# A seat for every job: one place per engine in the 44 positions of a batch, and value products in two runs

## The chip, the core and the metric

The kernel runs on one core of a Trainium2 chip. The metric is the device time of one execution in microseconds. TensorE (PE), VectorE (DVE), ScalarE (ACT), GpSimd (POOL) and the DMA-issuing engine SyncE (SP) each take their instructions in program order and meet only through semaphores.

## The reference

One transformer layer on X of 4 batches, 512 tokens and width 128 (16 heads of 8), in fp32:

```python
x = x + attention(layernorm(x))      # q, k, v projections, rope on q and k, causal softmax, W_o
x = x + ffn(layernorm(x))            # silu(x @ gate.T) * (x @ up.T) @ down.T, hidden 384, int weights / 127
```

## The kernel before

Each batch's 16 heads are worked in four groups of four heads (`g` 0 to 3), and each group in eleven positions (`p` 0 to 10): 44 positions a batch. Batch 0 (`first`) is written out, batches 1 and 2 are two turns of a hardware loop, batch 3 (`last`) is written out again. A group is run in three steps that overlap:

- Natural scores of the *next* group. At each position PE writes one step `nat_step` into one of three banks in turn, and DVE takes row maxima from it (`row_max`). `nat_step` of position p waits until the bank's reader three positions back is done. After the eleventh row maximum, POOL splits the maxima into three bf16 parts (`split_max`, four small instructions), PE transposes them (`max_T`, at position 2), ACT copies them out (mT, `ACT_AT` "max") and SP sends them by DMA into the extra rows of `qx` (`max_rows`).
- Transposed scores of the group itself. `st_step` i = 0 to 3 stand at positions 7 to 10, i = 4 to 9 at positions 0 to 5 of the next group. ACT exponentiates each (`exp_step`, the same places) out of two banks, so `st_step` i waits for exponential i - 2. POOL zeroes what is above the diagonal (`causal` 0, 1, 2, needing exponentials 4, 8 and 10).
- Value products. `pv_step` for four key blocks, 32 matmuls in fp32, stands at position 8 of the next group (`PV_AT`), in the order of key blocks 0, 1, 3, 2. Blocks 0 and 1 take three quarters of the columns. The first needs `causal` 0, the second and third `causal` 1, the last `causal` 2.

Everything else is a job with a place. The tables `PE_AT`, `DVE_AT` and `ACT_AT` give per group the position after whose `nat_step`, `row_max` or before whose `exp_step` a job is issued; `POOL_ORDER` gives POOL's jobs per group in order, without positions. In group 0 the rotated q and k of the next batch are projected (q, q_swap, k, k_swap), and DVE multiplies each by cosine or sine (`rotate`). Each of q and k is then split into three bf16 parts by a chain across POOL and ACT: part0 (POOL adds the two products, `split_rot` stage 0), a cast on ACT (q0 or k0), part1 (POOL subtracts), a second cast (q1 or k1), part2 (POOL subtracts). q's parts stand on POOL in group 0 and k's in group 1. SP stores q's parts to DRAM after `max_rows` of group 1 and k's after `max_rows` of group 2, and loads them back per heads; the first natural scores of the next batch, at group 3 position 0, wait for heads 0 to 7 of both.

The other jobs belong to the batch before: the outputs are turned and divided by DVE (turn0, norm0 for two groups, turn1, norm1 for the other two, then "back"), `w_o` on PE (group 1), `add_x`, spread, means on DVE, root2 (the inverse root) on POOL, centre0 and centre1 on DVE, `xn2_T` on PE, gate, up and down products on PE with tanh on ACT and two multiplications on DVE per chunk, and `add_y`. They share two banks: misc0 (max_T, q_swap, k_swap, w_o, gate) and misc1 (q, k, xn2_T, up, down). In batch 0 POOL also normalises the inputs of batches 2 and 3 (`centre1`), ahead of its jobs of groups 1 and 2.

Of the kernel before, what the change touches and what calls it, by code (L numbers as in the profile page):

```python
# [12 lines left out]
G = H // UH  # L13
# [40 lines left out]
PV_AT = 8  # L54
# [4 lines left out]
def turned_at(p):  # L59

    if p >= ST_AT:
# [22 lines left out]
def layer_kernel(nc, X_d, w_proj_d, w_ffn_d, ident_d, const_d, out_d):  # L84
    F32, BF16, I32 = mybir.dt.float32, mybir.dt.bfloat16, mybir.dt.int32
# [8 lines left out]
    with ctx:  # L94
# [95 lines left out]
        def _(pe):  # L190
# [106 lines left out]
            def body(b, first, last):  # L297
                for g in range(G):
                    u, at = b * G + g, PE_AT[g]
                    for p in range(POS):  # L300
# [30 lines left out]
                        if not last and g == 0:  # L331
                            if p == at["q"]:
# [3 lines left out]
                            if p == at["q_swap"]:  # L336
                                pe.wait_ge(mtc_done, u + 1)
                                project(b + 1, 1)
                            if p == at["k"]:
                                pe.wait_ge(rot_done, 4 * (b + 1) + 1)  # L340
                                project(b + 1, 2)
                            if p == at["k_swap"]:
                                pe.wait_ge(rot_done, 4 * (b + 1) + 2)
                                project(b + 1, 3)
                        if g == 1 and not first:
                            if p == at["w_o"]:
                                pe.wait_ge(mtc_done, u + 1)
                                w_o(b - 1)
                        if g == 2 and not first:
                            if p == at["xn2_T"]:  # L350
                                xn2_T(b - 1)
                            if p == at["gate0"]:
# [3 lines left out]
                            if p == at["up0"]:  # L356
                                gate_up(b - 1, 0, 1)
                            if p == at["gate1"]:
                                pe.wait_ge(gated_done, NC * (b - 1) + 1)
                                gate_up(b - 1, 1, 0)  # L360
                            if p == at["up1"]:
                                pe.wait_ge(h_done, NC * (b - 1) + 1)
                                gate_up(b - 1, 1, 1)
                            if p == at["gate2"]:
                                pe.wait_ge(gated_done, NC * (b - 1) + 2)
                                gate_up(b - 1, 2, 0)
                        if g == 3 and not first:
                            if p == at["up2"]:
                                pe.wait_ge(h_done, NC * (b - 1) + 2)
                                gate_up(b - 1, 2, 1)  # L370
                            for i in range(NB):
                                if p == at[f"down{i}"]:
                                    down(b - 1, i)
                        if g >= 2 and first:
                            if p == 4:
                                xn_T(g)
                            if p == 6:
# [9 lines left out]
                        if p == PV_AT and not (first and g == 0):  # L387
                            for kb in PV_ORDER:
# [89 lines left out]
        def _(dve):  # L478
# [57 lines left out]
            def rotate(b, n):  # L536

                dve.wait_ge(proj_done, 4 * b + n + 1)
# [68 lines left out]
            def body(b, first, last):  # L607
                for g in range(G):
                    u, at = b * G + g, DVE_AT[g]
                    for p in range(POS):  # L610
# [10 lines left out]
                        if g == 0:  # L621
                            if not first and p == at["turn1"]:
                                turn_pair(b - 1, 1)
                            for n, name in enumerate(("q", "q_swap", "k", "k_swap")):
                                if not last and p == at[name]:
                                    rotate(b + 1, n)
                        if g == 1 and not first:
                            if p == at["norm1"]:
                                normalise(b - 1, 1)
                            if p == at["back"]:  # L630
                                turn_back(ALL, 2 * b)
                            if p == at["add_x"]:
                                add_x(b - 1)
                            if p == at["spread"]:
                                spread2(b - 1)
                            if p == at["means"]:
                                means2(b - 1)
                            for half in range(2):
                                if p == at[f"centre{half}"]:
                                    centre2(b - 1, half)  # L640
                        for c in range(NC):
                            if not first and f"gate{c}" in at:
                                if p == at[f"gate{c}"]:
                                    hidden_gate(b - 1, c)
                                if p == at[f"up{c}"]:
                                    hidden_up(b - 1, c)
                        if g == 2 and p == at["turn0"]:
                            turn_pair(b, 0)
                        if g == 3:
                            if p == at["add_y"] and not first:  # L650
                                add_y(b - 1)
                            if p == at["norm0"]:
                                normalise(b, 0)
# [93 lines left out]
        def _(act):  # L747
# [51 lines left out]
            def body(b, first, last):  # L799
                for g in range(G):  # L800
                    u, at = b * G + g, ACT_AT[g]
                    for p in range(POS):
                        if p == at["max"]:
                            max_rows(u, b, g)
                        if g == 1 and p == at["values"]:
                            lay_values(b, first)
                        for n in range(2):
                            if g == 0 and not last and p == at[f"q{n}"]:
                                cast(b + 1, 0, n)
                            if g == 1 and not last and p == at[f"k{n}"]:  # L810
                                cast(b + 1, 1, n)
                        if g == 2 and not first and p == at["xn2_T"]:
                            xn2_T(b - 1)
                        for c in range(NC):
                            if not first and at.get(f"tanh{c}") == p:
                                tanh(b - 1, c)
                        if g >= 2 and first and p == 5:
                            xn_T(g)
                        if g >= 2 and first and p == 7:
# [61 lines left out]
        def _(pool):  # L881
# [62 lines left out]
            def body(b, first, last):  # L944
                for g in range(G):
# [6 lines left out]
                    for job in POOL_ORDER[g]:  # L952
                        if job == "root2" and not first:
                            root2(b - 1)
                        if job.startswith("part") and not last:
                            split_rot(b + 1, g, int(job[-1]))
# [185 lines left out]
```

## Time and profile before

| | us |
|---|---|
| time, median of 3 (lowest, highest) | 268.27 (267.87, 268.46) |
| profiled execution, its own time | 268.24 |
| its span, first to last instruction | 266.4 |
| PE busy in the span | 213.5 (80%) |
| DVE / ACT / POOL busy | 170.1 / 121.8 / 110.4 |

The batches begin on PE, with position 0 of group 0, at 32.5 us (batch 0), 88.8, 142.6 and 195.8; the last scores end near 248 and a tail follows. The mean granted TensorE clock is 0.949 of full speed; at full speed it is 2.4 GHz, in the low stretches 1.2 GHz.

### The profile page before, as it was taken

To read this page: it belongs to the slowest core of one execution; us is meant where nothing else is said; L and a number is where in the kernel's file an instruction comes from. 1 tells how busy PE (TensorE), PEld (TensorE's weight loads), DVE (VectorE), ACT (ScalarE), POOL (GpSimd) and SP (SyncE) were. 2 spreads that over 40 slices of the span, in tenths; PEclk is the share of its full clock that TensorE was granted. 3 is DMA by queue.
4 is the path that set the end of the run, shared out by engine and by line. 5 is a ranking of instruction groups with operands and counts; after the bars stand their busy time and mean duration, and the time that the engine had idled before them with its cause. 6 is when DMAs were issued, how large, how long until landed. Compare 5 with 4: busy or idle time off the path is not lost.

```text
span 266.4 us, 4847 instructions
## 1 busy us (share of the span) xinstructions
PE 213.5 (80%) x1534; PEld 113.9 (43%) x1534; DVE 170.1 (64%) x357; ACT 121.8 (46%) x247; POOL 110.4 (41%) x207
## 2 busy tenths in 40 slices
PE   7467886088949996978999978689988887998795
PEld 2222433035526442543474435334744543462365
DVE  1744999036446679575776796757765996630664
ACT  4016316065527555454364555543644745377031
POOL 7894025964522265552222655522222343042210
PEclk9995999759979999799999999999999999999889
DMA  6704740030632020306422203064222000001001
GB/s 183 227 0 101 195 64 0 0 120 2 184 61 64 2 63 2 121 2 183 60 52 55 63 0 120 0 185 57 52 50 65 2 1 4 0 4 39 0 0 42
DMA packets 16787, 16.16 MB, mean 61 GB/s; under 512 B 1889, under 2 KB 15425, under 8 KB 16769
## 3 DMA queue, kind: packets, MB, share of 16 engines
q1 hardware_dynamic: 16769, 15.93, 23.4%
q8 instruction: 10, 0.16, 0.3%
q14 instruction: 8, 0.07, 0.1%
HBM read 8.59 MB, written 6.95 MB: 58 GB/s over the span
## 4 chain that ended last, share of the span: by engine, by line
PE 48%; DVE 13%; POOL 13%; issue 11%; DMA 6%; ACT 6%; SPq 1%; POOLq 1%; ACTq 0%; DVEq 0%
PE o L232 11%; PE st L218 8%; PE misc L284 6%; PE nat L205 6%; DVE m_row L485 5%; PE nat L200 3%; ACT pT L753 3%; PE misc L292 3%; PE misc L259 3%; POOL xn L940 2%; POOL rstd L931 2%; DMA k_scr<-parts 2%; DMA kx<-k_scr 2%; DMA qx<-mT 2%; POOL rest L918 1%
## 5 line engine op out<-in xcount | busy, mean ns | idle before, releaser
L485 DVE TENSOR_REDUCE m_row<-nat 128x1 f32<-128x512 f32 (+3 forms) x176 | 106.7, 635 | 59.4 <-PE nat L205 58.8
L753 ACT ACTIVATE pT<-st 128x512 f32<-128x512 f32 x160 | 91.4, 593 | 74.4 <-PE st L218 73.0
L218 PE MATMUL st<-qx,kx 128*128 128x512 bf16 (+3 forms) x256 | 63.1, 311 | 12.3 <-ACT pT L753 10.9
L205 PE MATMUL nat<-kx,qx 128*128 128x512 bf16 (+3 forms) x256 | 64.8, 309 | 0.0
L908 POOL TENSOR_SCALAR_AFFINE_SELECT pT<-pT 128x512 f32<-128x512 f32 (+1 forms) x80 | 42.3, 551 | 47.6 <-ACT pT L753 47.6
L200 PE MATMUL nat<-mask,ident 128*128 128x128 bf16 (+2 forms) x176 | 44.2, 251 | 7.8 <-DMA kx<-k_scr 3.8
L232 PE MATMUL o<-pT,v_aug 128*32 128x256 f32 (+3 forms) x512 | 38.6, 443 | 0.0
L218 PEld LDWEIGHTS st<-qx,kx 128*128 128x128 bf16 x256 | 22.7, 100 | 35.3 <-ACT pT L753 20.2
L894 POOL CAST m_pad<-m_row 128x16 bf16<-128x16 f32 x16 | 3.7, 229 | 69.8 <-DVE m_row L485 44.2
L200 PEld LDWEIGHTS nat<-mask,ident 128*128 128x128 bf16 x176 | 17.7, 100 | 29.6 <-issue 12.9
L205 PEld LDWEIGHTS nat<-kx,qx 128*128 128x128 bf16 x256 | 24.4, 100 | 10.3 <-issue 2.2
L776 ACT ACTIVATE parts<-rest 128x512 bf16<-128x512 f32 x16 | 10.0, 629 | 39.2 <-POOL rest L918 20.9
L232 PEld LDWEIGHTS o<-pT,v_aug 128*32 128x32 f32 x512 | 14.4, 111 | 22.0 <-issue 19.4
L284 PE MATMUL misc<-xn2T,w_ffn 128*128 128x512 f32 x36 | 19.2, 615 | 4.6 <-DVE gated L592 3.1
L259 PE MATMUL misc<-xnT,w_proj 128*128 128x512 f32 (+1 forms) x32 | 16.8, 616 | 3.6 <-DVE rot L541 1.7
L541 DVE TENSOR_TENSOR rot<-misc,const 128x512 f32<-128x512 f32 x16 | 10.7, 676 | 0.2 <-PE misc L259 0.2
L550 DVE STREAM_TRANSPOSE o_tok<-o 128x512 f32<-128x512 f32 (+1 forms) x9 | 5.7, 644 | 7.7 <-PE o L232 7.7
L918 POOL TENSOR_TENSOR rest<-rot 128x512 f32<-128x512 f32 x6 | 7.6, 1267 | 6.8 <-DVE rot L541 6.8
L248 PE MATMUL misc<-ident,xn 128*128 128x128 f32 x28 | 4.5, 283 | 7.3 <-DVE xn L507 5.5
L292 PE MATMUL misc<-w_ffn,hT 128*128 128x128 f32 x72 | 10.1, 278 | 0.0
L940 POOL TENSOR_SCALAR xn<-x_sb,mean_var,rstd 128x128 f32<-128x128 f32 x12 | 9.7, 817 | 0.2
L394 PE MATMUL nat<-minus 128*128 128x512 bf16 x22 | 8.4, 561 | 1.4 <-POOL minus L963 1.4
(98 smaller groups left out, 208.8 us busy)
## 6 DMA issues: line engine op xcount, KB each, us to landing
qx<-q_scr SPq DMA_DIRECT2D x9, 192.0 KB
kx<-k_scr SPq DMA_DIRECT2D x9, 192.0 KB
q_scr<-parts SPq DMA_DIRECT2D x3, 384.0 KB, 2.4
k_scr<-parts SPq DMA_DIRECT2D x3, 384.0 KB, 2.6
qx<-q_scr SPq DMA_DIRECT2D x3, 384.0 KB
kx<-k_scr SPq DMA_DIRECT2D x3, 384.0 KB
x_sb<-in_x SPq DMA_DIRECT2D x1, 768.0 KB, 8.1
q_scr<-parts SPq DMA_DIRECT2D x3, 256.0 KB, 2.5
```

What stands on the lines that cost most here:

```text
L200: pe.matmul(o3[:, :, P * j:w], ident16[:, :], mask16[:, :].unsqueeze(1).broadcast_to([P, n, P]) if n > 1 else mask16[:, :].unsqueeze(1), s ...
L205: mm = pe.matmul(o3[:, a, :], qx[:, h, P * j:P * j + P], kx[:, h, 0:w], start=False, stop=True, skip_group_check=True)
L218: mm = pe.matmul(st_b[ST_SEQ[g * NS + i]][:, c:c + T - P * kb], kx[:, h, P * kb:P * kb + P], qx[:, h, P * kb:T], start=True, stop=True)
L232: mm = pe.matmul(o_b[32 * a:32 * a + 32, P * kb:T], v_aug[:, kb, UH * g + a, :], pT[:, g % 2, n, c:c + T - P * kb], start=(g % 2 == 0 and ...
L259: pe.matmul(m_b[PROJ_BANK[n]][:, :], w_proj[:, n, :], xnT[:, b, :], start=True, stop=True).then_inc(proj_done, 1)
L284: pe.matmul(m_b[n][:, :], w_ffn[:, n, P * c:P * c + P], xn2T[:, :], start=True, stop=True).then_inc(gu_done, 1)
L292: mm = pe.matmul(m_b[1][:, P * i:P * i + P], hT[:, c, P * i:P * i + P], w_ffn[:, 2, P * c:P * c + P], start=(c == 0), stop=(c == NC - 1))
L485: dve.reduce_max(m_row[:, g % 2, NB * a0 + j:NB * (a0 + n - 1) + j + 1:NB], nat_b[NAT_SEQ[g * NN + i]][:, 0:n * w].rearrange("p (a k) -> p ...
L541: dve.tensor_tensor(rot[:, n, :], m_b[PROJ_BANK[n]][:, :], cos if n % 2 == 0 else sin, ALU.mult).then_inc(rot_done, 1)
L753: act.activation(pT[:, g % 2, i, 0:w], st_b[ST_SEQ[g * NS + i]][:, 0:w], ACT.Exp, scale=SCALE).then_inc(exp_done, 1)
L908: pool.affine_select(out=v, in_=v, compare_op=ALU.is_ge, fill=0.0, base=0, pattern=[[0, hi - lo], [1, P]], channel_multiplier=-1).then_inc ...
L940: last = pool.tensor_scalar(xn[:, i, :], x_sb[:, i, :], mean_var[:, i, 0:1], rstd[:, i:i + 1], ALU.subtract, ALU.mult)
```

## The change

Every job gets one place (group, position) for each engine. The tables become one each:

```diff
-PV_AT = 8
+PV_RUNS = {7: (0, 1), 9: (3, 2)}
-PE_AT = [{"q": 0, "q_swap": 4, "k": 6, "k_swap": 10},
-         {"w_o": 4},
-         {"xn2_T": 1, "gate0": 4, "up0": 5, "gate1": 7, "up1": 9, "gate2": 10},
-         {"up2": 0, "down0": 4, "down1": 5, "down2": 6, "down3": 7}]
-DVE_AT = [{"q": 1, "q_swap": 5, "k": 7, "turn1": 10, "k_swap": 10},
-          {"norm1": 0, "back": 1, "add_x": 5, "spread": 6, "means": 7, "centre0": 9, "centre1": 10},
-          {"gate0": 6, "up0": 6, "gate1": 8, "up1": 9, "turn0": 10},
-          {"gate2": 0, "up2": 1, "add_y": 8, "norm0": 9}]
-POOL_ORDER = [["causal0", "causal1", "part0", "causal2", "part1", "max", "part2"],
-              ["causal0", "part0", "causal1", "causal2", "part1", "part2", "root2", "max"],
+PE_AT = {"q": (0, 0), "q_swap": (0, 4), "k": (0, 6), "k_swap": (0, 10), "w_o": (1, 4), "xn2_T": (2, 2), "gate0":
+         (2, 4), "up0": (2, 6), "gate1": (2, 8), "up1": (2, 8), "gate2": (3, 0), "up2": (3, 1), "down0": (3, 4),
+         "down1": (3, 5), "down2": (3, 5), "down3": (3, 8), "xn_T": 0, "v": 6}
+DVE_AT = {"q": (0, 0), "q_swap": (0, 5), "k": (0, 6), "turn1": (0, 9), "k_swap": (0, 10), "norm1": (1, 0),
+          "back": (1, 1), "add_x": (1, 5), "spread": (1, 6), "means": (1, 7), "centre0": (1, 10), "centre1": (1,
+          10), "gate0": (2, 5), "up0": (2, 5), "gate1": (2, 5), "up1": (2, 8), "turn0": (2, 10), "gate2": (3,
+          0), "up2": (3, 1), "add_y": (3, 5), "norm0": (3, 7)}
+POOL_ORDER = [["causal0", "causal1", "causal2", "q_sum", "q_rest", "q_last", "max"],
+              ["causal0", "causal1", "causal2", "k_sum", "k_rest", "root2", "max", "k_last"],
               ["causal0", "causal1", "causal2", "max"],
               ["causal0", "causal1", "causal2", "max"]]
-ACT_AT = [{"max": 3, "q0": 7, "q1": 9},
-          {"max": 3, "values": 1, "k0": 2, "k1": 6},
-          {"max": 3, "xn2_T": 2, "tanh0": 5, "tanh1": 8},
-          {"max": 3, "tanh2": 0}]
+ACT_AT = {"max": 2, "q0": (0, 8), "q1": (0, 10), "values": (0, 9), "k0": (1, 8), "k1": (1, 10), "xn2_T": (2, 2),
+          "tanh0": (2, 4), "tanh1": (2, 6), "tanh2": (3, 0), "xn_T": 4, "v": 6}
...
-                        if p == PV_AT and not (first and g == 0):
-                            for kb in PV_ORDER:
+                        if p in PV_RUNS and not (first and g == 0):
+                            for kb in PV_RUNS[p]:
```

q_sum, q_rest and q_last (and k's) are the former part0, part1 and part2. In batch 0, `xn_T` of batches 2 and 3 moves on PE from position 4 to 0 of groups 2 and 3, and its copy on ACT from 5 to 4. The waits of every job and all arithmetic stay as they are; the order of the four projections, for which the new `PROJ_TURN` is written, comes out as before. The tail behind the last batch is not touched.

## Rows read from the trace of the kernel before

**Rows 1.** Timeline, batch 0: start, duration, engine, work [idle before, releaser]

```profile
48.03 3.14 POOL L940 TENSOR_SCALAR xn<-x_sb,mean_var,rstd 128x128 f32<-128x128 f32 x4
...
51.74 1.26 POOL L918 TENSOR_TENSOR rest<-rot 128x512 f32<-128x512 f32 x1
...
53.04 0.63 ACT L776 ACTIVATE parts<-rest 128x512 bf16<-128x512 f32 x1 [8.00 <-POOL rest L918]
...
54.05 0.26 ACT L757 ACTIVATE mT<-misc 48x128 bf16<-48x128 bf16 x1
...
54.21 0.60 PE L218 MATMUL st<-qx,kx 128*128 128x256 bf16 x2 [8.09 <-ACT pT L753]
...
56.64 0.61 PE L218 MATMUL st<-qx,kx 128*128 128x512 bf16 x1
...
67.03 1.63 SPq L1010 DMA_DIRECT2D k_scr<-parts  x3
...
77.49 0.29 PE L200 MATMUL nat<-mask,ident 128*128 128x128 bf16 x1 [3.76 <-DMA kx<-k_scr]
```

**Rows 2.** Timeline, batch 2: where PE's weight loads waited

```profile
143.50 0.30 PEld L259 LDWEIGHTS misc<-xnT,w_proj 128*128 128x128 f32 x2 [0.80 <-issue]
...
157.43 0.11 PEld L218 LDWEIGHTS st<-qx,kx 128*128 128x128 bf16 x2 [0.56 <-ACT pT L753]
...
158.34 0.10 PEld L200 LDWEIGHTS nat<-mask,ident 128*128 128x128 bf16 x1 [0.80 <-DVE m_row L485]
...
160.77 0.97 PEld L274 LDWEIGHTS misc<-w_proj,oT 128*128 128x128 f32 x8 [2.32 <-ACT mT L757]
...
170.47 0.42 PEld L248 LDWEIGHTS misc<-ident,xn 128*128 128x128 f32 x4 [2.44 <-DVE xn L507]
...
173.15 0.30 PEld L284 LDWEIGHTS misc<-xn2T,w_ffn 128*128 128x128 f32 x2 [0.78 <-ACT mT L757]
...
177.25 0.30 PEld L284 LDWEIGHTS misc<-xn2T,w_ffn 128*128 128x128 f32 x2 [1.31 <-DVE gated L592]
...
178.21 0.38 PE L218 MATMUL st<-qx,kx 128*128 128x512 bf16 x1
```

**Rows 3.** Timeline, batch 2: durations for the new chains

```profile
155.03 0.20 POOL L894 CAST m_pad<-m_row 128x16 bf16<-128x16 f32 x1 [1.84 <-DVE m_row L485]
...
156.07 0.22 POOL L900 TENSOR_TENSOR m_pad<-m_rest,m_pad 128x16 bf16<-128x16 f32 x1
...
156.18 0.71 ACT L788 ACTIVATE v_aug<-v_nat 128x256 f32 x2
...
163.40 0.77 POOL L908 TENSOR_SCALAR_AFFINE_SELECT pT<-pT 128x256 f32<-128x256 f32 x2 [0.84 <-ACT pT L753]
...
166.11 1.16 POOL L924 TENSOR_TENSOR parts<-rest,parts 128x512 bf16<-128x512 f32 x1 [0.81 <-ACT parts L776]
...
167.63 1.05 POOL L931 TENSOR_TENSOR rstd<-rstd,power 128x4 f32<-128x4 f32 x1
...
181.35 0.10 PEld L200 LDWEIGHTS nat<-mask,ident 128*128 128x128 bf16 x1 [0.41 <-issue]
...
185.03 0.59 ACT L797 ACTIVATE th<-misc 128x512 f32<-128x512 f32 x1
...
190.11 0.56 DVE L485 TENSOR_REDUCE m_row<-nat 128x1 f32<-128x384 f32 x1 [0.44 <-PE nat L205]
...
192.82 0.68 DVE L605 TENSOR_TENSOR x<-misc,x 128x512 f32<-128x512 f32 x1
```

**Rows 4.** Windows (us; busy PE, PEld, DVE, ACT, POOL; clock, DMA): loop turns, W_o

```profile
88.77:142.60 53.83, 47.60 (x361) 25.86 (x360) 39.02 (x77) 27.50 (x55) 22.19 (x44) 0.97 0.26 67
142.60:195.82 53.22, 46.16 (x362) 25.14 (x360) 39.00 (x77) 27.40 (x55) 22.20 (x44) 1.00 0.27 66
...
106.89:111.50 4.61, 4.61 (x24) 2.99 (x24) 2.46 (x8) 1.62 (x3) 2.54 (x5) 0.63 0.47 173
160.78:163.94 3.16, 3.10 (x23) 2.26 (x23) 1.53 (x3) 1.51 (x3) 1.76 (x4) 1.00 0.43 162
```

More of the change, by code:

```diff
@@ L298, in body @@
                 for g in range(G):
-                    u, at = b * G + g, PE_AT[g]
+                    u = b * G + g
                     for p in range(POS):
@@ L330, in body @@
                             max_T(u)
-                        if not last and g == 0:
-                            if p == at["q"]:
+                        if not last:
+                            if (g, p) == PE_AT["q"]:
                                 if not first:
@@ L536, in rotate @@
             def rotate(b, n):
-                dve.wait_ge(proj_done, 4 * b + n + 1)
+                turn = n if isinstance(b, int) and b == 0 else PROJ_TURN.index(n)
+                dve.wait_ge(proj_done, 4 * b + turn + 1)
                 if n % 2 == 0 and not (isinstance(b, int) and b == 0):
@@ L620, in body @@
                                               ALU.mult).then_inc(const_done, 1)
-                        if g == 0:
-                            if not first and p == at["turn1"]:
-                                turn_pair(b - 1, 1)
[L624 to L628, printed above, removed]
+                        for n, name in enumerate(("q", "q_swap", "k", "k_swap")):
+                            if not last and (g, p) == DVE_AT[name]:
+                                rotate(b + 1, n)
@@ L629, in body @@
+                        if not first:
+                            if (g, p) == DVE_AT["turn1"]:
+                                turn_pair(b - 1, 1)
+                            if (g, p) == DVE_AT["norm1"]:
                                 normalise(b - 1, 1)
-                            if p == at["back"]:
+                            if (g, p) == DVE_AT["back"]:
                                 turn_back(ALL, 2 * b)
-                            if p == at["add_x"]:
+                            if (g, p) == DVE_AT["add_x"]:
@@ L633, in body @@
                                 add_x(b - 1)
-                            if p == at["spread"]:
+                            if (g, p) == DVE_AT["spread"]:
                                 spread2(b - 1)
-                            if p == at["means"]:
+                            if (g, p) == DVE_AT["means"]:
                                 means2(b - 1)
                             for half in range(2):
-                                if p == at[f"centre{half}"]:
+                                if (g, p) == DVE_AT[f"centre{half}"]:
@@ L640, in body @@
                                     centre2(b - 1, half)
                         for c in range(NC):
-                            if not first and f"gate{c}" in at:
-                                if p == at[f"gate{c}"]:
+                            if not first:
+                                if (g, p) == DVE_AT[f"gate{c}"]:
                                     hidden_gate(b - 1, c)
-                                if p == at[f"up{c}"]:
+                                if (g, p) == DVE_AT[f"up{c}"]:
@@ L646, in body @@
                                     hidden_up(b - 1, c)
-                        if g == 2 and p == at["turn0"]:
+                        if (g, p) == DVE_AT["turn0"]:
                             turn_pair(b, 0)
[L649 to L653, printed above, removed]
+                        if (g, p) == DVE_AT["add_y"] and not first:
+                            add_y(b - 1)
@@ L655, in rotated @@
+                        if (g, p) == DVE_AT["norm0"]:
+                            normalise(b, 0)
             def rotated(w):
@@ L954, in body @@
                             root2(b - 1)
-                        if job.startswith("part") and not last:
-                            split_rot(b + 1, g, int(job[-1]))
+                        if job[2:] in STAGES and not last:
+                            split_rot(b + 1, "qk".index(job[0]), STAGES.index(job[2:]))
                         if job.startswith("causal") and not (first and g == 0):
```

54 lines of the change are left out of this document (27 added, 27 removed).

## Prediction

> **What bounds the kernel now.** I read the page's busy shares first: PE leads, DVE is second, and no engine is full. So the question is where PE waits, and it is read from the timelines of the four batches with PE's idle gaps and what released them. Three kinds show. In batch 0 there are two large ones: PE idles 8.09 us before 54.21, because ACT sits 8.00 us in front of the first cast of k with the exponentials queued behind it, and PE idles 3.76 us before 77.49 for the load of K of the next batch [rows 1]. In each loop batch there are seven smaller ones, all visible as waits of the weight loader: 0.80 (q for the divided outputs of the batch before), 0.56 (a score step for an exponential), 0.80 (a natural score for a row maximum), 2.32 (W_o for mT), 2.44 (xn2_T), 0.78 (gate for mT) and 1.31 (gate1 for the first gated chunk), together 9.0 us [rows 2]. I count by the weight loader, because the matmuls' own gaps leave out the drain of the one before. The windows show batches of 53.83 and 53.22 us; only the first has a granted clock below full, and it falls right behind the W_o wait: from W_o to the value products it takes 4.61 us at 0.63 of the clock, against 3.16 at full clock in the next turn [rows 4]. So a wait costs its own length, and once in two turns some 1.45 us more, of which the batch keeps 0.61.
>
> **Batch 0, group 1: the casts of k move from positions 2 and 6 to 8 and 10.** The removed wait is ACT's. Old chain on POOL: the inputs of batch 2 are normalised until 51.17 (48.03 + 3.14), causal0, then part0 of k until 53.00, then the cast, and only then the last exponentials of group 0 and mT at 54.05 [rows 1]. New: ACT meets no cast before position 8, so mT follows max_T at position 2. POOL's maxima, though, now stand behind q_last. Cast q1 waits behind the copy of the values (0.71) and an exponential; I put q_last's end at 44.1 and the end of the four small instructions, 1.26 in all (155.03 to 156.29 [rows 3]), at 45.3, so mT is at 45.7, 8.3 us earlier. Score step 0 comes 2.6 us behind the start of mT, the time of SP's send (54.05 to 56.64 [rows 1]): at 48.3. What is late next is POOL: with the same work ahead of it the normalising ends near 50.5, causal0, causal1 and causal2 near 53.2, k_sum 54.5, cast 55.2, k_rest 56.4, maxima 57.6, and k_last behind them 58.8. The value products wait for causal0 until 51.2 and, split in two, are through by 54.7 (full clock) or 57.6 (half clock). mT of group 2 then comes at 58.3, and SP, which must send it first (0.75), stores K at 59.1; at half clock, where the row maxima come last, at 62. Now it does so at 67.03. I take 60. From there to the first scores of batch 1 took 10.46 us (67.03 to 77.49 [rows 1]) and these transfers don't change: 70.5 instead of 77.49. PE itself would be there by 66.7, so the load still ends the wait. **Gain 7.0 us; bounds 5 and 8.** Moving the casts later costs nothing here as long as k_last beats mT of group 2 to SP: by these numbers it is 0.3 us behind SP's send, which covers it.
>
> **A loop batch: what goes.** W_o's 2.32 goes: ACT in front of cast k0 was what held mT, as in batch 0; then W_o needs only the turned outputs, which are there as early as now. The 0.80 for q goes because norm0 moves from (3,9) to (3,7), the 0.56 and the 0.80 of group 1 because the copy of the values leaves (1,1) and turn1 leaves (0,10). Gate's 0.78 goes with mT one place earlier. xn2_T's 2.44 and gate1's 1.31 are replaced by the following. All 9.0 are counted as removed.
>
> **What comes.** Hand-overs between engines are taken as 0.1 us, behind PE as 0.2.
> (a) max_T of group 1 waits for maxima that now stand behind q_last. Chain from the end of the second value run, at position 9: values 0.71, exponential 0.59, cast 0.63, q_last 1.16, four small instructions 1.26 [rows 1, 3], hand-overs 0.5: 4.8 us. PE's own work meanwhile: k_swap 0.96 (as gate1, 177.25 to 178.21 [rows 2]), and by columns at 2.4 GHz three score steps of 512, 0.64, and natural steps 10, 0, 1, 2 of 1024 and three times 640, 1.23: 2.9 with a tenth lost. Idle 1.9.
> (b) max_T and xn2_T of group 2 wait behind k_sum, cast, k_rest, root2. From score step 9 of group 1: two exponentials 1.2, causal2 0.77, k_sum 1.26, cast 0.63, k_rest 1.16, root2 1.05 behind a small instruction of some 0.3, maxima 1.26 [rows 1, 3], hand-overs 0.6: 8.2 us. PE's own work meanwhile: eight natural steps 2.3 and six score steps 1.3 by columns, value products 2.4 (178.21 to 181.35 [rows 2, 3] less two score steps and a natural one), and 0.5 for a second run and for score step 0, whose maxima arrive 0.3 late: 6.5. Idle 1.7. k_last behind the maxima saves 1.16 here.
> (c) gate1 of DVE stands at (2,5), but PE issues its product at (2,8). DVE then holds row maxima 6, 7 and 8 back; PE may run on to natural step 8 (three banks) and stops at step 9. From the end of gate1: 0.2, tanh 0.59, product 0.68, row maximum 0.56, hand-overs 0.1 [rows 3]: 2.1; up1 and a score step cover 1.15. Idle 0.95. tanh1 at (2,6) likewise holds exponential 0, but that is done before the row maximum is.
> (d) add_y at (3,5) waits for down3 at (3,8): 0.2, 0.68, 0.56, 0.1 [rows 3], covered by one score step: idle 1.2.
> (e) The second run of value products. The trace has one run per group; behind it the weight loader waits 0.41 [rows 3], and that is the upper bound for each of four more; the lower is nothing. I take 0.15, as PE issues on within a tenth on either side: 0.6 a batch.
> (f) Waits too short for my list, and those of tanh2 and gate2 moved to (3,0), whose chain ends just before max_T of group 3: 1.0, between 0 and 2.
> Sum 7.3, against 9.0: **gain 1.7 a batch, 3.4 for two; bounds -1 and 3 each.** Batch 1 also keeps the 0.6 that its low clock cost, if W_o no longer waits. SP's queue: k's store stands behind the send of mT as before, and its load has over 3 us to spare in the loop, so cast k1 and k_last at the end of group 1 cost nothing there; without that spare they would cost what they are late.
> The clock: short idles come oftener now, at (a) to (d), each shorter than the 2.32. In a sentence by itself: the Trainium skill (TensorE: Matmul & The Clock Gate, A second HAM failure mode) tells of a kernel in which frequent short idles between groups of matmuls made the clock swing between its levels. Here 2.32 and 2.44 us brought it down once in four such waits of the two turns [rows 2, 4], so I charge nothing, and make it a rival.
>
> **Batch 3.** No projections and no splits, so (a) and (b) shrink to the value copy and the maxima. mT one place earlier removes a wait of score step 0 and of gate; both halves of centre behind row maximum 10 bring the maxima 0.5 earlier, while xn2_T then follows max_T; (c) stays, (d) doesn't hold PE since no row maxima follow. I take a gain of 1.8, between 0 and 2.7. The tail is the same.
>
> **Sum.** Against the profiled execution's own 268.24 us (span 266.4 and 1.8 around it; the median of three is 268.27): 7.0 + 3.4 + 0.6 + 1.8 = 12.8, so **255.4 us**. With every term near its poorer bound, 5 + 0 + 0 + 0.5, it is 262.7; near the better, 8 + 2 x 2.5 + 0.6 + 2.5, it is 252.1.
>
> **Rivals.**
> 1. The loop gives nothing back: (a) to (d) eat the 9.0, because DVE and POOL now wait ahead of PE. For it speaks that four jobs stand before their producers; against it that most of each chain is covered. 268.24 - 7.0 - 1 = 260.
> 2. Batch 0 gains less: PE's idle until 51.2 drops the clock, and POOL, with k_sum behind all three causals, makes K late by more than I think, so that the store gains 3 instead of 7. Then 259.4 with the loop's gain, 263 without.
> 3. Slower: the clock. Each new idle of about 1 us or more, (a) to (d) in two batches and in batch 3, and those of batch 0, is followed by a stretch at 1.2 GHz at the price of 1.45 us of rows 4. There are some 13 such places; from nine of them on the 12.8 are gone, and all 13 give 255.4 + 18.9 = 274. By the rule of the skill's page above this would happen; by the one full-clock turn, with seven idles, it doesn't.
> 4. The change does not do what it says: K's load ends the wait at 77.5 as before because the transfers, not their start, set it. Against it: the store's issue follows SP's send of mT directly. 262.5 at best, 266 if the loop gives little.
>
> **Chances.** Forecast 0.58; rival 1 0.18; rival 2 0.10; rival 3 0.05; rival 4 0.05; the good end or better 0.04. The range goes from 251.0 to 263.0. A measurement of this kernel can tell about 0.2% (0.5 us) from no change: faster 0.91, same 0.03, slower 0.06.
>
> **What would show it.** In the trace after: no wait of ACT before cast k0 in group 1 of batch 0 that holds mT, mT near 45.7, K's first store near 60 and the first scores of batch 1 near 70.5. In the loop: W_o without a wait for mT; new waits of the weight loader at max_T of groups 1 and 2, and at natural step 9 of groups 2 and 3 behind row maxima; batches of about 51.5. The prediction is wrong if K's store stays past 64, if the loop's windows show a clock below full with batches over 53, or if the idles at (c) and (d) are above 2 us.

## The result, and the profile after

The changed kernel takes 250.68 us (median of four runs, 249.16 to 252.51), against 268.37 for the kernel before, run beside it on the same chip: 0.934 of it, 95% interval 0.927 to 0.941. The profiled execution took 250.44 us with a span of 248.6, so 17.8 us of span are gone; its mean granted clock is 0.979. PE's busy share and granted clock in the page of after (tenths, 40 slices):

```profile
PE   7556797798599988897989978989879999898595
PEclk9997999799979999999999999999999999999999
```

The clock row dips three times, before batch 0, in its group 1 (near 46 us) and near 71 us, and is full from there on. The windows of the loop turns and of batch 3 up to its last value products (columns as in [rows 4]) read:

```profile
79.25:130.24 50.99, 45.09 (x354) 24.32 (x360) 37.76 (x75) 27.91 (x54) 22.19 (x44) 1.00 0.29 70
130.24:181.09 50.85, 45.29 (x354) 24.36 (x360) 37.89 (x76) 28.12 (x54) 22.19 (x44) 1.00 0.28 69
181.09:228.12 47.03, 41.68 (x332) 21.30 (x336) 29.99 (x62) 28.71 (x56) 16.09 (x40) 1.00 0.07 16
```

| from PE's first natural step of group 0 | before | after | |
|---|---|---|---|
| start of batch 0 (32.71 by the timeline; the 32.5 given above is 0.2 early) | 32.7 | 31.7 | -1.0 |
| batch 0 | 56.1 | 47.5 | -8.5 |
| batch 1 | 53.8 | 51.0 | -2.8 |
| batch 2 | 53.2 | 50.9 | -2.4 |
| batch 3, to its last value products | 49.7 | 47.0 | -2.7 |
| tail | 20.8 | 20.5 | -0.3 |

In batch 0, ACT's copy of the values of batches 2 and 3 moved too, from position 7 to 6, which the list of the change leaves out.

The largest part lies in batch 0. Its timeline after answers [rows 1]:

```profile
41.24 1.15 POOL L923 TENSOR_TENSOR parts<-rest,parts 128x512 bf16<-128x512 f32 x1 [0.94 <-ACT parts L775]
...
44.02 0.27 ACT L756 ACTIVATE mT<-misc 48x128 bf16<-48x128 bf16 x1 [1.29 <-PE misc L246]
...
45.65 3.13 POOL L939 TENSOR_SCALAR xn<-x_sb,mean_var,rstd 128x128 f32<-128x128 f32 x4
...
51.24 1.27 POOL L917 TENSOR_TENSOR rest<-rot 128x512 f32<-128x512 f32 x1
...
52.54 0.63 ACT L775 ACTIVATE parts<-rest 128x512 bf16<-128x512 f32 x1 [4.08 <-POOL rest L917]
...
56.53 0.26 ACT L756 ACTIVATE mT<-misc 48x128 bf16<-48x128 bf16 x1
...
57.59 2.08 SPq L1009 DMA_DIRECT2D k_scr<-parts  x3
...
67.98 0.29 PE L202 MATMUL nat<-mask,ident 128*128 128x128 bf16 x1 [2.69 <-DMA kx<-k_scr]
```

ACT still waits 4.08 us for k_sum, but mT of group 1 is now ahead of that wait, at 44.02 instead of 54.05. From there all else follows: SP's store of K at 57.59 instead of 67.03, the first scores of batch 1 at 67.98 instead of 77.49. The load still ends PE's wait, and the way from store to scores is as long as it was (10.39, 10.46 before).

In the loop, the weight loader's waits of 0.5 us and more in batch 1 answer [rows 2]; q and W_o have none any more. The row behind them is PE's own for the step of 116.65: what it waits for there is the load of K.

```profile
87.14 0.10 PEld L202 LDWEIGHTS nat<-mask,ident 128*128 128x128 bf16 x1 [0.62 <-DVE m_row L485]
...
93.93 0.10 PEld L246 LDWEIGHTS misc<-ident,m_pad 128*128 128x128 bf16 x1 [1.93 <-issue]
...
98.94 0.10 PEld L202 LDWEIGHTS nat<-mask,ident 128*128 128x128 bf16 x1 [0.62 <-issue]
...
102.70 0.11 PEld L220 LDWEIGHTS st<-qx,kx 128*128 128x128 bf16 x2 [0.52 <-ACT pT L752]
...
104.32 0.10 PEld L246 LDWEIGHTS misc<-ident,m_pad 128*128 128x128 bf16 x1 [1.29 <-issue]
...
110.74 0.10 PEld L202 LDWEIGHTS nat<-mask,ident 128*128 128x128 bf16 x1 [0.62 <-issue]
...
113.98 0.10 PEld L202 LDWEIGHTS nat<-mask,ident 128*128 128x128 bf16 x1 [1.51 <-DVE m_row L485]
...
116.65 0.10 PEld L202 LDWEIGHTS nat<-mask,ident 128*128 128x128 bf16 x1 [0.73 <-DVE m_row L485]
...
125.71 0.10 PEld L202 LDWEIGHTS nat<-mask,ident 128*128 128x128 bf16 x1 [0.62 <-issue]
...
128.13 0.10 PEld L202 LDWEIGHTS nat<-mask,ident 128*128 128x128 bf16 x1 [1.42 <-DVE m_row L485]
```

```profile
116.66 0.23 PE L202 MATMUL nat<-mask,ident 128*128 128x128 bf16 x1 [0.62 <-DMA kx<-k_scr]
```

### The profile page after: what moved, and what is told of

Same layout as the page of the kernel before. It is cut to its first block, busy times and chain, and to the rows that moved or that the text cites. A ratio compares the mean times of both kernels' runs of the same rounds, so it can differ in the third digit from the quotient of the medians.

```text
span 248.6 us, 4820 instructions
## 1 busy us (share of the span) xinstructions
PE 206.9 (83%) x1508; PEld 110.2 (44%) x1534; DVE 167.5 (67%) x357; ACT 123.1 (50%) x247; POOL 110.1 (44%) x207
## 4 chain that ended last, share of the span: by engine, by line
PE 49%; DVE 12%; POOL 12%; issue 9%; DMA 9%; ACT 5%; SPq 2%; POOLq 0%; ACTq 0%; DVEq 0%
PE o L234 12%; PE nat L207 8%; PE st L220 8%; DMA kx<-k_scr 5%; DVE m_row L485 5%; PE nat L202 5%; PE misc L286 4%; PE misc L294 3%; PE misc L261 2%; POOL xn L939 2%; ACT pT L752 2%; DMA k_scr<-parts 2%; POOL rstd L930 2%; POOL qx L962 1%; DVE stats L492 1%
## 5 line engine op out<-in xcount | busy, mean ns | idle before, releaser
L485 DVE TENSOR_REDUCE m_row<-nat 128x1 f32<-128x512 f32 (+3 forms) x176 | 103.8, 632 | 26.8 <-PE nat L207 25.4
L752 ACT ACTIVATE pT<-st 128x512 f32<-128x512 f32 x160 | 89.9, 593 | 50.7 <-PE st L220 38.1
L207 PE MATMUL nat<-kx,qx 128*128 128x384 bf16 (+3 forms) x252 | 62.4, 304 | 0.0
L220 PE MATMUL st<-qx,kx 128*128 128x384 bf16 (+3 forms) x236 | 54.6, 300 | 3.4 <-ACT pT L752 2.1
L234 PE MATMUL o<-pT,v_aug 128*32 128x256 f32 (+3 forms) x512 | 40.9, 438 | 4.0 <-POOL pT L907 2.8
L220 PEld LDWEIGHTS st<-qx,kx 128*128 128x128 bf16 x256 | 22.7, 100 | 24.8 <-ACT pT L752 11.5
L893 POOL CAST m_pad<-m_row 128x16 bf16<-128x16 f32 x16 | 4.0, 252 | 57.6 <-DVE m_row L485 30.3
L234 PEld LDWEIGHTS o<-pT,v_aug 128*32 128x32 f32 x512 | 12.8, 109 | 22.8 <-issue 14.3
L593 DVE SCALAR_TENSOR_TENSOR gated<-th,misc 128x512 f32<-128x512 f32 x9 | 6.2, 684 | 11.1 <-ACT th L796 11.1
L796 ACT ACTIVATE th<-misc 128x512 f32<-128x512 f32 x9 | 5.4, 597 | 13.5 <-PE misc L286 13.5
L606 DVE TENSOR_TENSOR x<-misc,x 128x512 f32<-128x512 f32 x3 | 2.1, 692 | 14.2 <-PE misc L294 14.2
L246 PE MATMUL misc<-ident,m_pad 128*128 128x128 bf16 x16 | 3.5, 221 | 7.8 <-POOL m_pad L899 7.6
```

The source lines that it names most:

```text
L207: mm = pe.matmul(o3[:, a, :], qx[:, h, P * j:P * j + P], kx[:, h, 0:w], start=False, stop=True, skip_group_check=True)
L220: mm = pe.matmul(st_b[ST_SEQ[g * NS + i]][:, c:c + T - P * kb], kx[:, h, P * kb:P * kb + P], qx[:, h, P * kb:T], start=True, stop=True)
L234: mm = pe.matmul(o_b[32 * a:32 * a + 32, P * kb:T], v_aug[:, kb, UH * g + a, :], pT[:, g % 2, n, c:c + T - P * kb], start=(g % 2 == 0 and ...
L485: dve.reduce_max(m_row[:, g % 2, NB * a0 + j:NB * (a0 + n - 1) + j + 1:NB], nat_b[NAT_SEQ[g * NN + i]][:, 0:n * w].rearrange("p (a k) -> p ...
L752: act.activation(pT[:, g % 2, i, 0:w], st_b[ST_SEQ[g * NS + i]][:, 0:w], ACT.Exp, scale=SCALE).then_inc(exp_done, 1)
```

## Experiments

Each kernel is read through one view of one profiled execution: the starts of the sixteen mT copies on ACT's timeline, whose differences are the lengths of the groups (batch 0: the four from the first mT on; batch 3: the last three). A group of batch 2 runs from mT of group 0 to that of group 1, and so on. The time is the median of all executions. us:

| kernel | time | of before (95%) | batch 0 | 1 | batch 2 by groups | 3 |
|---|---|---|---|---|---|---|
| before | 268.37 | | 58.0 | 53.9 | 14.0 + 12.4 + 14.8 + 12.0 = 53.2 | 36.1 |
| after | 250.68 | 0.934 (0.927, 0.941) | 48.1 | 51.1 | 12.6 + 10.4 + 15.0 + 12.8 = 50.9 | 33.9 |
| e1 casts of k alone | 257.90 | 0.964 (0.956, 0.972) | 52.2 | 52.4 | 11.2 + 13.4 + 14.8 + 12.0 = 51.5 | 36.0 |
| e2 casts undone | 264.91 | 0.987 (0.979, 0.995) | 53.4 | 55.6 | 15.2 + 12.1 + 15.0 + 12.8 = 55.1 | 33.8 |
| e3 one run | 243.95 | 0.912 (0.905, 0.918) | 47.1 | 48.5 | 11.8 + 10.4 + 15.1 + 11.2 = 48.5 | 32.6 |
| e4 three waits | 248.63 | 0.926 (0.921, 0.932) | 50.1 | 49.4 | 10.9 + 11.9 + 14.8 + 11.5 = 49.1 | 32.9 |
| e5 q_last late | 252.23 | 0.944 (0.938, 0.949) | 50.4 | 50.6 | 11.0 + 11.9 + 15.0 + 12.8 = 50.8 | 33.9 |
| e10 split alone | 268.43 | 1.002 (0.998, 1.007) | 57.6 | 54.2 | 14.2 + 12.5 + 15.0 + 12.0 = 53.8 | 36.4 |
| e12 mT later | 256.78 | 0.967 (0.962, 0.972) | 49.0 | 52.9 | 13.0 + 11.6 + 15.2 + 13.0 = 52.8 | 35.2 |
| e14 xn2_T first | 254.27 | 0.957 (0.951, 0.963) | 49.4 | 53.2 | 12.7 + 11.9 + 14.6 + 12.8 = 52.1 | 34.0 |
| e16 values late | 249.71 | 0.937 (0.932, 0.942) | 49.5 | 50.7 | 11.4 + 11.0 + 15.0 + 12.8 = 50.3 | 33.9 |
| e8 one run, gate1 | 243.30 | 0.910 (0.904, 0.916) | 45.8 | 48.6 | 11.8 + 10.4 + 14.6 + 11.2 = 48.1 | 32.6 |
| e11 and q_last in the loop | 245.20 | 0.917 (0.911, 0.923) | 47.5 | 49.5 | 11.0 + 12.1 + 14.9 + 11.2 = 49.2 | 32.7 |
| e17 e8, load split | 237.39 | 0.892 (0.888, 0.897) | 43.5 | 47.1 | 11.8 + 10.4 + 13.8 + 11.2 = 47.3 | 32.7 |

Times of one kernel spread by about 1% to either side (the kernel before beside the experiments: 264.4 to 270.7), so differences of parts are read from the groups. The edits below show only the entries that change.

**e1 and e2: the casts of k.** e1 is the kernel before with

```diff
-["causal0", "part0", "causal1", "causal2", "part1", "part2", "root2", "max"]
+["causal0", "causal1", "causal2", "part0", "part1", "root2", "max", "part2"]
-"k0": 2, "k1": 6
+"k0": 8, "k1": 10
```

> The kernel before with one part of the change alone: the casts of k go from positions 2 and 6 of group 1 to 8 and 10, and POOL takes part0 and part1 of k behind the three causals and part2 behind the maxima. Theory 1 (the casts of k in front of the exponentials were what held mT, in batch 0 and, through mT, W_o and the gate in every loop batch): batch 0 shortens by about 8 us, from 56.1 to about 48, W_o's wait of 2.32 us is gone in the loop, and what xn2_T waits for stays; each loop batch gains 1 to 1.5 us; 257 us, between 255.5 and 260. Rival (the gain of the change comes from the split value runs and the other new places): 266 to 268 us with batch 0 near 56.

Measured 257.90, the time of the theory. Batch 0 shortens by 5.8 and not by 8: its first group loses 8.1 (19.4 to 11.3), but the next, which has a stretch at the low clock, is 2.5 longer. In batch 2 the group behind mT of group 0 is 2.7 us shorter, as W_o's wait says (0.57 of it stays), but the next is 1.1 longer: 1.7 in all. e2 puts the same two places back into the changed kernel (`"k0": (1, 1), "k1": (1, 6)`, POOL in the old order).

> The changed kernel with the same part undone: casts of k at positions 1 and 6 of group 1 (in the table of the changed kernel the place before the exponential that the old table's 2 stood at, with the copy of the values gone from there), POOL's order of group 1 with k_sum behind causal0 and k_rest, k_last ahead of the maxima. Theory 1: batch 0 is back near 56 us (plus 8), and the loop batches lose some 2 us each: 262 to 263 us. Rival (the other parts gain by themselves): 253 us or less.

Measured 264.91, some 2 us beyond the theory: 5.3 us come back in batch 0 and over 4 in each loop turn, so more of it lies in the loop than the theory had. The casts are the main cause, 14 of the 17.7 us counted from this side and 10.5 from the other: the parts of the change are not additive.

**e3 and e10: the split value products.** e3 is the changed kernel with

```diff
-PV_RUNS = {7: (0, 1), 9: (3, 2)}
+PV_RUNS = {8: (0, 1, 3, 2)}
```

> The changed kernel with the value products in one run of four key blocks at position 8, as before, all else as changed. Theory 1 (a run costs a hand-over of the weight loader, 0.4 to 0.6 us each, and the second one buys nothing): 1 run less per group, 15 groups at 0.15 to 0.25 us: 247 to 249 us. Rival (the split shortens the stretch in which PE writes no scores, so that ACT and DVE, which read them, are fed earlier; a part of what the loop gained more than forecast): slower, 252 to 255 us.

Measured 243.95: the split costs 6.7 us, two to three times what the theory of this run put on it. Where, in batch 2: 0.8 from group 0 to 1, none from there to group 3, and 1.6 from group 3 to the next batch. There the wait for `add_y` at natural step 9, 1.42 us in the rows of after, is gone. The likely reason: one run at position 8 keeps PE at work while DVE catches up, and with two runs 16 of the 32 matmuls stand behind the step that waits. e10 makes the split alone, in the kernel before.

> The kernel before with the value products in two runs, at positions 7 and 9, and nothing else changed. Theory (a second run costs PE 0.46 us in every group, as the weight loads' starts show it between the changed kernel and the one with one run, in place of the 0.15 us of the forecast): 15 groups, plus 5 to 7 us: 273 to 275 us. By the forecast's 0.15: 270.4 us. Rival (the waits that the kernel before has in groups 1 and 2 absorb it): 268 to 270 us.

Measured 268.43, no change that can be told: the rival's time. By groups the split costs 0.2, 0.1, 0.2 and 0.0, which is 0.6 in batch 2. That is no price of a second run by itself: other waits shrink beside it, as the rival says. xn2_T's, 2.44 in [rows 2], is down to 0.94, and q's from 0.80 to 0.55:

```profile
170.45 0.42 PEld L248 LDWEIGHTS misc<-ident,xn 128*128 128x128 f32 x4 [0.94 <-DVE xn L507]
```

So the split costs 0.6 us a batch in the kernel before and 2.4 in the changed one, 1.6 of them in the stretch with `add_y`'s wait.

**e4 and e5: the new waits.** e4 moves three places of the changed kernel:

```diff
-"gate1": (2, 5)   "tanh1": (2, 6)   "add_y": (3, 5), "norm0": (3, 7)   "q_last", "max"
+"gate1": (2, 8)   "tanh1": (2, 8)   "add_y": (3, 8), "norm0": (3, 8)   "max", "q_last"
```

> The changed kernel with its three largest new waits taken away by places: q_last on POOL behind the maxima of group 0 (so that max_T of group 1 waits 1.93 us less), gate1 on DVE and tanh1 on ACT at (2,8), where PE issues the product (1.51 us), and add_y and norm0 of DVE at (3,8), where PE issues down3 (1.42 us). Theory 1 (each wait stands on PE's path and costs its length): 4.8 us in each loop batch, 1.5 in batch 3, less what the jobs behind then wait for; 241 to 245 us. Rival (the loop is bound by DVE's and ACT's work per position, and idles only move): 248 to 251 us.

Measured 248.63, the rival's time, with 4.86 us of waits in a batch aimed at and 1.8 gained: 1.3 of it is `add_y`'s (12.8 to 11.5), and 0.3 is gate1's. q_last's 1.93 us only move: group 0 to 1 is 1.7 shorter, 1 to 2 is 1.5 longer. e5 moves q_last alone.

> The changed kernel with q_last behind the maxima on POOL in group 0 and nothing else: one of the three places of the run e4_three_waits by itself. There batch 0 was 2.0 us longer than in the changed kernel, and in the loop the wait of max_T (1.93 us) went while DVE's division took 1.19 us beside q_last instead of 0.44 and two new waits of the weight loader stood behind it (1.19 and 0.57). Theory (q_last ahead of the maxima, which the forecast booked as a cost only, is worth more in batch 0 than it costs in the loop, because the normalising on POOL starts behind it): batch 0 plus 2, each loop batch minus 0.2 to 0.6, 251 to 252.5 us. Rival (the two turns of the loop get the 1.93 back each): 248 to 249.5 us.

Measured 252.23, as the theory had it: -1.6, +1.5 in the loop, and batch 0 2.3 longer (a part of that at a low clock, see below). The timelines of e4 (POOL, DVE, then the weight loader) show why it moves:

```profile
94.67 1.15 POOL L923 TENSOR_TENSOR parts<-rest,parts 128x512 bf16<-128x512 f32 x1
...
94.91 1.19 DVE L561 TENSOR_TENSOR o_nat<-o_tok,denom 128x256 f32<-128x256 f32 x1
...
96.75 0.10 PEld L202 LDWEIGHTS nat<-mask,ident 128*128 128x128 bf16 x1 [1.19 <-DVE m_row L485]
...
97.44 0.97 PEld L276 LDWEIGHTS misc<-w_proj,oT 128*128 128x128 f32 x8 [0.57 <-issue]
```

The division of the outputs starts while q_last runs on POOL and takes 1.19 us. In the changed kernel q_last is all but done by then, and the division takes 0.44 (the second row is POOL's first small copy of the maxima):

```profile
92.27 0.44 DVE L561 TENSOR_TENSOR o_nat<-o_tok,denom 128x256 f32<-128x256 f32 x1
92.38 0.39 POOL L893 CAST m_pad<-m_row 128x16 bf16<-128x16 f32 x1
```

In e4 row maximum and the turned outputs behind the division are late, and a natural step and W_o wait for those (1.19 and 0.57).

**e12, e14, e16: three small places.** Each puts one of them back in the changed kernel: mT (ACT "max" from 2 to 3), xn2_T and centre0 (PE (2,2) to (2,1), DVE (1,10) to (1,9)), the copy of the values (ACT (0,9) to (1,1)).

> The changed kernel with mT (the copy of the transposed maxima on ACT) back at position 3 of every group, one exponential later. From the start of mT of group 1 to that of group 2 a loop batch took 12.36 us before, 10.40 in the changed kernel and 13.43 with the casts of k alone, so something beside the casts shortens that stretch. Theory A (it is mT, whose place decides when SP can send the maxima and when W_o or the gate find their bank free): 0.5 to 1 us in each of 15 groups where ACT is the late one, about 1.5 us a loop batch, 253 to 256 us. Rival (mT is not what the next job waits for): 250 to 251 us.

> The changed kernel with xn2_T on PE back at position 1 of group 2, ahead of max_T, and centre0 on DVE back at (1,9). Theory B (ahead of max_T, xn2_T waits for DVE's two centre jobs and POOL's root2 as it did before, 2.44 us, and with it the maxima): group 1 to group 2 of the loop goes from 10.40 back to 11.5 to 12.4 us, 1 to 2 us a batch in batches 1 to 3, 253 to 256 us. Rival (the maxima on POOL are late in any case, by k_rest and root2 ahead of them, and the order of the two transposes changes nothing): 250 to 251 us.

> The changed kernel with ACT's copy of the values back at (1,1). Theory C (at (1,1) it holds an exponential and a score step back, 0.56 and 0.80 us of waits in the kernel before; at (0,9) it makes cast q1 and with it q_last and max_T later, part of the 1.93 us): the two about cancel in the loop, 0 to plus 0.7 us a batch, and in batch 0 an earlier q_last gains 0.5: 250 to 252 us. Rival (the values' place is the rest of the loop's gain): plus 1 to 1.5 us a loop batch, 252.5 to 254 us.

Measured 256.78, 254.27 and 249.71. The place of mT is worth 0.9, 1.8, 1.9 and 1.3 us in the four batches, 5.9 together, a little beyond theory A. The rows show, for batch 1 of e12, max_T's weight load, ACT's exponential and mT, and the wait that is back at the gate; then mT of the changed kernel:

```profile
93.75 0.10 PEld L246 LDWEIGHTS misc<-ident,m_pad 128*128 128x128 bf16 x1 [1.94 <-issue]
...
94.32 0.60 ACT L752 ACTIVATE pT<-st 128x512 f32<-128x512 f32 x1 [1.81 <-PE st L220]
94.82 0.26 ACT L756 ACTIVATE mT<-misc 48x128 bf16<-48x128 bf16 x1
...
106.70 0.30 PEld L286 LDWEIGHTS misc<-xn2T,w_ffn 128*128 128x128 f32 x2 [0.68 <-ACT mT L756]
```

```profile
94.22 0.27 ACT L756 ACTIVATE mT<-misc 48x128 bf16<-48x128 bf16 x1 [1.51 <-PE misc L246]
```

At position 3, mT stands behind an exponential which itself waits 1.81 us for the score step that PE issues behind max_T. So mT comes 1.07 us after max_T's weight load (93.75), and in the changed kernel 0.29 us after it (93.93 to 94.22). In e14 the old wait of [rows 2] is back as theory B says, in the loop (group 1 to 2 from 10.4 to 11.9):

```profile
104.92 0.42 PEld L250 LDWEIGHTS misc<-ident,xn 128*128 128x128 f32 x4 [2.52 <-DVE xn L507]
```

In batch 3 e14 loses only 0.1, against theory B, and its 1.3 in batch 0 come with a stretch at the low clock. e16 refutes its rival, and in the loop theory C too, which put the old place at nothing to 0.7 us worse: batches 1 and 2 are 0.4 and 0.6 us shorter with it. max_T's wait of 1.93 is not among the waits of e16 any more; 0.57 for W_o is new. So the new place of the values costs the loop, and what speaks for it is batch 0, 1.4 longer in e16, with a low clock in it.

**e8, e11, e17: can it be better still?** e8 is e3 with gate1 and tanh1 at (2,8); e11 has, besides, q_last behind the maxima in batches 1 and 2.

> The changed kernel with the value products in one run at position 8 and with gate1 on DVE and tanh1 on ACT at (2,8), where PE issues the product. Theory (a job of DVE that stands three positions ahead of its product holds the row maxima back, and in the kernel with one run that is its longest wait, 1.65 us in the loop): 1.2 to 1.6 us less in each of three batches than with one run alone (243.95): 239 to 240.5 us. Rival (the row maxima are late anyway, the wait moves to the next step): 243 to 244.5 us.

> The kernel of e8_one_run_gate1 with q_last behind the maxima of group 0 in batches 1 and 2 only, batch 0 as changed. Theory (max_T's wait of 1.57 us in group 1 is on PE's path): 0.5 to 1.5 us less in each loop batch, 1 to 3 us less than that kernel. Rival (q_last then runs beside DVE's division and stretches it by 0.75 us, and the next natural step waits for that): within 0.5 us of it.

Measured 243.30 and 245.20. e8 is e3 within the spread, as its rival says. e11 is worse than both theories: the division beside q_last takes 1.44 us, and groups 0 to 2 take 23.1 instead of 22.2. In e8 natural step 0 of group 3, the first scores of the next batch, waits for K (PE's timeline, then SP's):

```profile
114.10 0.23 PE L202 MATMUL nat<-mask,ident 128*128 128x128 bf16 x1 [1.35 <-DMA kx<-k_scr]
...
102.62 0.75 SPq L1038 DMA_DIRECT2D qx<-mT  x1
103.50 2.41 SPq L1009 DMA_DIRECT2D k_scr<-parts  x3
...
107.01 0.38 SPq L1032 DMA_DIRECT2D qx<-q_scr  x1
107.89 0.33 SPq L1032 DMA_DIRECT2D kx<-k_scr  x1
```

K's store at 103.50, K's load at 107.89, the scores at 114.10: 10.6 us, the same chain as in batch 0. In the loop of the changed kernel it cost 0.62 us in batch 1; here it costs 1.35 and, in batch 2, 0.81. e17 halves what the first scores need (main lines; the second half gets a semaphore of its own):

```diff
-LOADS = [(0, 8, 1), (8, 12, 2), (12, 16, 3)]
+LOADS = [(0, 4, 1), (8, 12, 2), (12, 16, 3), (4, 8, 1)]
...
+                        load(b + 1, 3, 0)
+                        load(b + 1, 3, 1)
```

> The kernel of e8_one_run_gate1 with the load of the first eight heads' q and k split: heads 0 to 3 first, which is all that the first natural scores of the next batch need, then heads 4 to 7 with a semaphore of their own. Theory (in every kernel so far the stretch from mT of group 2 to mT of group 3 is 14.6 to 15.2 us, because the chain of SP's send, the store of K, and the loads of q and K, about 10.5 us from the store to the first scores, ends it; that is why taking gate1's wait away gave nothing): half the bytes ahead of the first scores save some 2.5 us of the chain; batch 0, whose wait is 2.8 us, gains 2 to 2.5, batches 1 and 2, whose wait is 1.35, gain 1 to 1.4 each: 238 to 239.5 us. Rival (PE or DVE is the bound of that stretch, or four transfers take longer than two): 242.5 to 245 us.

Measured 237.39, 0.6 us better than the theory, 0.892 of the kernel before and 13.3 us below the changed one. From K's store to the first scores of batch 1 it now takes 7.5 us (57.35 to 64.86, timelines of SP and PE below) and PE waits 0.44 for it; against e8 the groups from 2 to 3 lose 2.3 us in batch 0 and 1.4 and 0.9 in the loop.

```profile
57.35 1.70 SPq L1011 DMA_DIRECT2D k_scr<-parts  x3
...
64.86 0.23 PE L202 MATMUL nat<-mask,ident 128*128 128x128 bf16 x1 [0.44 <-DMA kx<-k_scr]
```

The clock row of its page has no dip left, though PE's waits at (a) and (b), 1.57 and 1.29, are still there. It is one execution: the other five have a mean granted clock of 0.978 to 0.986.

```profile
PEclk9999999999999999999999999999999999999999
```

## Why the prediction was right, and where it was wrong

Forecast 255.4 us, range 251.0 to 263.0; measured 250.68, 0.3 us below the range. Sign and mechanism were right. The step that failed is the sum: its terms give 12.8, and 17.8 us of span went. Of the 4.9 that the table shows beyond the sum, 1.5 lie in batch 0 (q_last's end and K's store put too late), 1.2 in the loop (waits priced by the length of their rows), 0.9 in batch 3, and 1.3 in the start and the tail, put at nothing without a reason.

**Batch 0, 7.0 forecast, 8.5 measured, bounds 5 and 8.** Each step of the chain came in the forecast order, 1.6 to 1.8 us ahead of its time and the store 2.4: normalising ended at 48.78 (50.5), value products began at 49.43 (51.2), mT of group 2 came at 56.53 (58.3), the store at 57.59 (60). One us of that is no gain of the batch: it began 1.0 earlier. The rest is the first term, q_last, put at 44.1 and ended at 42.39 (41.24 + 1.15), and the choice of 60 between 59.1 and 62 for the clock. In this execution the stretch behind the wait for causal0 ran at full clock; in six of the experiments (e1, e3, e4, e5, e14, e16) 3 to 3.5 us of it have a granted clock near 0.5 (the low level, 1.2 GHz), as the windows of after and of e16 show, and the group is 0.8 to 2.7 us longer, the most in e4 and e5, which have the late q_last in it too:

```profile
49.00:57.00 8.00, 7.16 (x68) 3.71 (x69) 4.53 (x8) 4.16 (x9) 6.98 (x12) 1.00 0.00 1
```

```profile
48.00:52.00 4.00, 3.43 (x19) 0.86 (x20) 0.00 (x0) 0.31 (x1) 3.66 (x6) 0.57 0.00 0
```

So the low-clock end of that bound is real, but it isn't in the profile of after.

**A loop batch, 1.7 forecast, 2.4 in batch 2; batch 1 with its 0.6 for the clock 2.3 forecast, 2.8 measured.** The waits that go went: W_o and q have none. The new ones came near their sizes: (a) 1.93 for 1.9, (b) 1.29 and 0.52 for 1.7, (c) 1.51 for 0.95, (d) 1.42 for 1.2; (f) can't be picked out of the rows. For (e) the rows show 0.62 behind the first run of each group, four times a batch, where I had 0.41 as the most; PE is busy in that time, and (d) and (e) can't be priced apart (2.4 together by e3).

What failed is to price a wait by the length of its row, in both directions. Moving q_last to remove (a) gains nothing, since q_last beside the division costs it again (e5): the order that I booked as a cost of 1.9 brings the division from 0.84 us in the kernel before to 0.44. Removing (a) by the place of the values gains 0.6 (e16). (c) gains 0.3 of its 1.51 (e4); in batch 1 of e4 the load of K is what the next scores then wait for. (d) gains 1.3 (e4), but only because the split leaves it uncovered (e3). Nor do the rows carry the gain: the weight loader's waits of 0.5 us and more add up to 8.2 and 9.6 us in batches 1 and 2 before and to 9.9 and 9.2 after. I counted batch 2's waits for both batches, but xn2_T's is 1.67 in batch 1, and left out 0.55 at 184.34. By the windows, PE's idle time in batch 2 falls by 1.5 us (53.22 - 46.16 against 50.85 - 45.29) and its busy time by 0.9; the after window has 354 matmul records for 362 before, with 360 weight loads in both, so this division is rough.

The 3 us to spare for K's load were not there either. In batch 2 before, its last bytes move at 183.3 and the first scores start at 184.35; in batch 0 after, PE starts 0.9 us after the last bytes (67.1 and 67.98). So some 0.2 us were to spare there, an estimate from these times, and in batch 1 after PE waits 0.62 for it.

**The place of mT was worth more than I gave it.** By itself it had the gate's 0.78 in each loop batch and a share of batch 3's 1.8. Undone in the changed kernel it costs 5.9 us (e12). The parts are not additive, so this doesn't say how much of the missing 4.9 is its.

**Batch 3, 1.8 forecast, 2.7 measured**, at the upper bound of 2.7; of these, 1.3 is mT's by e12.

**The start and the tail, nothing forecast, 1.3 measured.** That is no effect of the change: the first projection for batch 1 starts at 30.9 to 33.0 us in the fourteen kernels, whose code up to there is the same, and the profile of before had the latest. It goes with the clock of that stretch: where the mean granted clock from 17 to 29 us is 0.58 to 0.72 (before 0.72, e2, e4, e8, e10), the projection starts at 32.6 to 33.0, and where it is 0.83 to 1.00 (after 0.86 and the other eight) at 30.9 to 32.4. So 1.0 us of the span's 17.8 is the luck of the two profiled executions. The range left this spread out, and its low end was put at 251.0 although the better bounds add up to 17.3, or 250.9. Both are faults of the range.

**The rivals.** Rival 1 (the loop gives nothing back) fell, though its mechanism is there: by e3, `add_y` ahead of its product and the split take 2.4 us a batch together. Rival 2 fell: the store came 9.4 us earlier. Rival 3 fell: with five such waits of 0.7 to 1.9 us in the first turn and four in the second, all three windows stand at a granted clock of 1.00. The rule weighed in the forecast (the Trainium skill, TensorE: Matmul & The Clock Gate, A second HAM failure mode) is not borne out by these windows. The low clock can come back in the loop, though: in e14 xn2_T waits 2.52 us in both turns, and behind the first wait, from 106.5 to 109.5, the granted clock is 0.50, behind the second 1.00. Rival 4 fell as it was put, because the load moves with its store; as the next bound it is right, as e17 shows.

What stays open: why the clock is low behind the same wait in some executions and not in others, and which edits beside the casts, mT and xn2_T make up the loop's gain (norm0, turn1 and the places of gate and up were not undone by themselves).

## What to carry to other kernels

On an engine that works in order, ask of every job what stands in front of it and what that waits for: the cheapest large gain here was to take a copy out from behind an exponential, and a cast with a long wait out from in front of one. A wait's price isn't the length of its row: it is what is left when the next late thing (here a shared engine, then a transfer) takes over, so undo one place at a time and read the group, not the row. Work that has its operands early, such as the value products here, can be kept whole at the place where the engine would otherwise wait; splitting it cost 6.7 us in this kernel and nothing that can be told in the one before.

## What the runs showed of the hardware

The division on DVE (`o_nat`, two inputs in SBUF) and a POOL instruction on SBUF don't run side by side. Where POOL does nothing or only its small copies, the division takes 0.42 to 0.46 us. Beside q_last it takes 0.84 (before, q_last from 156.25 for 1.16 us, the division from 156.85), 1.19 (e4), 1.20 (e5) and 1.44 (e11, where both start at 92.07), and each time it ends 0.27 to 0.29 us after q_last does (96.10 against 95.82 in e4), while q_last keeps its 1.15 or 1.16 us. It isn't q_last alone: in e16 the division beside a causal select takes 0.69 us and ends 0.27 after it. Where the division has started first, POOL is the one that is late: the copy at 92.38 of the changed kernel takes 0.39 us, at most other places 0.20. By the Trainium skill (SBUF — State Buffer, SBUF: two separate sides) a DVE instruction with two SBUF inputs and a POOL instruction that reads SBUF exclude each other for the whole instruction, and the one that starts first goes first; these rows agree.

The transfer of K to the next batch ends PE's wait in batch 0 of every kernel, and in some loop turns (0.62 us in batch 1 after, 1.35 and 0.81 in e8). Where it does, it takes 9.8 to 10.9 us from the start of K's store to the first scores in the kernels before, after and e8, with the store of 768 KB and then 768 KB of q and K to be loaded; with half of the load behind the first scores it takes 7.5 us in batch 0.
